# Ranks of the edges in a graph network kernel: key rows brought by a transfer per group, two look-up banks, picks one group later, and no wait of GpSimd for the ranks

## The edit

The row of keys is no longer made by a matmul. A transfer per group copies the 512 keys as int32 from DRAM to all 128 partitions (256 KB, four buffers), and VectorE's compares read them from SBUF. The look-up has two PSUM banks in place of one, `same` has three buffers in place of two, and `pick` and `add_up` come one group later in the order of ScalarE and TensorE. The transfers are issued by ScalarE in the attention layer and by SyncE in the plain-sum layer. In the second half of the plain-sum layer GpSimd waits for the ranks no more; its wait for `laid` stays.

```diff
                 self.keys = [sb(st, f"keys{k}", [EP, CH]) for k in range(2)]
-                self.key_rows = [sb(st, f"key_rows{k}", [2, CH * EP], BF16) for k in range(2)]
-                self.parts = sb(st, "parts", [2, 1, EP], BF16)
+                self.key_wide = [sb(st, f"key_wide{n}", [EP, GR * EP], I32) for n in range(4)]
                 self.wide = [sb(st, f"wide{n}", [NP, 2, GR * EP], BF16)[:, :, :] for n in range(3)] if wide is None else wide
...
                 self.place = [sb(st, f"place{n}", [NP, NB]) for n in range(2 * GROUPS)]
-                self.same = [sb(st, f"same{n}", [EP, GR * EP], BF16) for n in range(2)]
+                self.same = [sb(st, f"same{n}", [EP, GR * EP], BF16) for n in range(3)]
                 self.part = [sb(st, f"part{n}", [NB, GR * EP]) for n in range(2)]
...
                 self.back_ps = bank[:, 512 - GR * BATCH:].rearrange("p (g m) -> p g m", g=GR)
-                self.row_ps = ps(st, "row_ps", [EP, GR * EP])
-                self.look_ps = ps(st, "look_ps", [NB, GR * EP])
+                self.look_ps = [ps(st, f"look_ps{n}", [NB, GR * EP]) for n in range(2)]
                 self.pos_ps = ps(st, "pos_ps", [BATCH, GR * EP])
...
                      "looked", "picked", "rank_counted", "ranked", "pos_out", "pos_back", "pos_kept"))
-                self.keys_in = [K.sem(f"keys_in{k}") for k in range(2)]
+                self.keys_in = [K.sem(f"keys_in{n}") for n in range(4)]
                 self.wide_in = [K.sem(f"wide_in{n}") for n in range(3)]
...
                 return b if last else None
-            def fetch(self, eng, who, r):
-                K.wait(eng, who, self.rowed, GROUPS * (r - 1))
-                at = self.chunk(r) * CH * EP
-                eng.dma_start(self.key_rows[r % 2][:, :], lh_rows[:, at:at + CH * EP]).then_inc(self.keys_in[r % 2], 16)
-            def key_row(self, n):
-                r, q = divmod(n, GROUPS)
-                return self.key_rows[r % 2][:, q * GR * EP:(q + 1) * GR * EP]
...
-            def row(self, pe, n):
+            def fetch(self, eng, who, n):
+                K.wait(eng, who, self.sames, n - 3)
                 r, q = divmod(n, GROUPS)
-                if q == 0:
-                    pe.wait_ge(self.keys_in[r % 2], 16 * (r // 2) + 16)
-                K.wait(pe, "pe", self.sames, n)
-                nc.tensor.matmul(self.row_ps[:, :], self.parts[:, 0, :], self.key_row(n), start=True, stop=True).then_inc(self.rowed, 1)
+                at = (self.chunk(r) * CH + q * GR) * EP
+                eng.dma_start(self.key_wide[n % 4][:, :], on_all(A["src_t"][at:at + GR * EP], EP)).then_inc(self.keys_in[n % 4], 16)
...
                 K.wait(pe, "pe", self.sames, n + 1)
-                nc.tensor.matmul(self.pos_ps[:, :], self.selectb[:, at], self.same[n % 2][:, :], start=False, stop=last).then_inc(self.ranked, 1)
+                nc.tensor.matmul(self.pos_ps[:, :], self.selectb[:, at], self.same[n % 3][:, :], start=False, stop=last).then_inc(self.ranked, 1)
...
                 self.count(pe, 0)
-                self.row(pe, 0)
...
             def group_pe(self, pe, n):
...
                 r, q = divmod(n, GROUPS)
-                more = n + 1 < self.groups
-                K.wait(pe, "pe", self.shown, n + 1, self.placed, (n + GROUPS - 1) // GROUPS, self.picked, n)
-                nc.tensor.matmul(self.look_ps[:, :], self.place[n % (2 * GROUPS)][:, :], self.hot_lo_t[n % 2][:, :], start=True, stop=False)
-                nc.tensor.matmul(self.look_ps[:, :], self.big[:, :], self.hot_hi_t[n % 2][:, :], start=False, stop=True).then_inc(self.looked, 1)
-                if n:
-                    self.add_up(pe, n - 1)
-                if q == 2:
-                    if r and self.ended(r - 1) is not None:
-                        self.turn_back(pe, self.ended(r - 1), r + 1)
-                    if r + 1 < self.chunks:
-                        self.count(pe, r + 1)
-                if more:
-                    self.row(pe, n + 1)
+                K.wait(pe, "pe", self.shown, n + 1, self.placed, (n + GROUPS - 1) // GROUPS, self.picked, n - 1)
+                nc.tensor.matmul(self.look_ps[n % 2][:, :], self.place[n % (2 * GROUPS)][:, :], self.hot_lo_t[n % 2][:, :], start=True, stop=False)
+                nc.tensor.matmul(self.look_ps[n % 2][:, :], self.big[:, :], self.hot_hi_t[n % 2][:, :], start=False, stop=True).then_inc(self.looked, 1)
+                if n > 1:
+                    self.add_up(pe, n - 2)
+                if q == 2 and r + 1 < self.chunks:
+                    self.count(pe, r + 1)
+                if q == 3 and r and self.ended(r - 1) is not None:
+                    self.turn_back(pe, self.ended(r - 1), r + 1)
...
+                self.add_up(pe, self.groups - 2)
                 self.add_up(pe, self.groups - 1)
...
             def pick(self, act, n):
...
                 K.wait(act, "act", self.looked, n + 1, self.ranked, n - 1)
-                nc.scalar.activation(self.part[n % 2][:, :], self.look_ps[:, :], ACT.Relu, bias=self.minus_big[0:NB, 0:1]).then_inc(self.picked, 1)
+                nc.scalar.activation(self.part[n % 2][:, :], self.look_ps[n % 2][:, :], ACT.Relu, bias=self.minus_big[0:NB, 0:1]).then_inc(self.picked, 1)
...
                     self.lift(act, n + 1)
-                self.pick(act, n)
-                if q == 1 and r and self.ended(r - 1) is not None:
+                if n:
+                    self.pick(act, n - 1)
+                if q == 2 and r and self.ended(r - 1) is not None:
                     self.take_pos(act, self.ended(r - 1), r * GROUPS)
...
+                self.pick(act, self.groups - 1)
                 self.take_pos(act, self.at[-1][0], self.groups)
...
-                pair = node_of[0:2, 0:1].to_broadcast([2, EP])
-                c.link(nc.vector.tensor_scalar(self.parts[:, 0, :], pair, 127.0, 1.0, ALU.mult, ALU.add))
                 c.link(nc.vector.tensor_scalar(self.minus_p[:, :], node_of[:, 0:1], -1.0, None, ALU.mult))
...
             def group_dve(self, dve, c, n):
...
                 r, q = divmod(n, GROUPS)
-                same, key = self.same[n % 2], self.keys[r % 2]
+                same, key = self.same[n % 3], self.keys[r % 2]
                 if q == 0:
...
                     dve.wait_ge(self.hots, r + 1)
-                K.wait(dve, "dve", self.rowed, n + 1, self.ranked, n - 1)
+                K.wait(dve, "dve", self.keys_in[n % 4], 16 * (n // 4) + 16, self.ranked, n - 2)
+                rows = self.key_wide[n % 4]
...
                 def same_before(g):
                     at = slice(g * EP, (g + 1) * EP)
-                    return nc.vector.scalar_tensor_tensor(same[:, at], self.row_ps[:, at], key[:, q * GR + g:q * GR + g + 1], before[0:EP, 0:EP],
+                    return nc.vector.scalar_tensor_tensor(same[:, at], rows[:, at], key[:, q * GR + g:q * GR + g + 1], before[0:EP, 0:EP],
                                                           ALU.is_equal, ALU.mult)
...
                 def same_later(g):
                     ahead = same[:, (g + 1) * EP:]
-                    return nc.vector.scalar_tensor_tensor(ahead, self.row_ps[:, (g + 1) * EP:], key[:, q * GR + g:q * GR + g + 1], ahead,
+                    return nc.vector.scalar_tensor_tensor(ahead, rows[:, (g + 1) * EP:], key[:, q * GR + g:q * GR + g + 1], ahead,
                                                           ALU.is_equal, ALU.add)
...
                 act.wait_ge(keys_stored, 32)
-                R.fetch(act, "act", 0)
                 for n in range(3):
+                    R.fetch(act, "act", n)
                     R.widen(act, "act", n)
...
                             R.widen(act, "act", r * GROUPS + q + 3)
-                        if q == 0 and r + 1 < AHEAD:
-                            R.fetch(act, "act", r + 1)
+                            R.fetch(act, "act", r * GROUPS + q + 3)
                 R.end_act(act)
...
                 for r in range(RANKED):
-                    R.fetch(sp, "sp", r)
                     for q in range(GROUPS):
+                        R.fetch(sp, "sp", r * GROUPS + q)
                         R.widen(sp, "sp", r * GROUPS + q)
...
                         if t < MID:
                             K.wait(pool, "pool", counted, EACH * (t - 1))
-                        else:
-                            K.wait(pool, "pool", R.ranked, min(GROUPS * (t - MID - 2) + quarter, GROUPS * RANKED))
```

More of the change, by code:

```diff
@@ L994, in __init__ @@
                 self.back_ps = bank[:, 512 - GR * BATCH:].rearrange("p (g m) -> p g m", g=GR)
-                self.row_ps = ps(st, "row_ps", [EP, GR * EP])
-                self.look_ps = ps(st, "look_ps", [NB, GR * EP])
+                self.look_ps = [ps(st, f"look_ps{n}", [NB, GR * EP]) for n in range(2)]
                 self.pos_ps = ps(st, "pos_ps", [BATCH, GR * EP])
-                (self.ready, self.hots, self.widened, self.lifted, self.shown, self.placed, self.rowed, self.sames, self.looked,
```

(5 more changed lines are left out.)

## The program it belongs to

```python
    edge_index = jnp.stack([src, dst])
    h = jnp.maximum(_layernorm(x, axis=-1), 0.0)
    x = x + _L0_gnn_ref(h, edge_attr3_2x32, src, dst, ...)     # attention over destinations: en = feat_src[src]
    h = jnp.maximum(_layernorm(x, axis=-1), 0.0)
    x = x + _L1_gnn_ref(h, edge_index, 12500)                  # plain sum: segment_sum(h[src], dst)
    h = jnp.maximum(_layernorm(x, axis=-1), 0.0)
    x = x + _L2_gnn_ref(h, edge_index, edge_attr_4, edge_attr_8, 12500, ...)
    h = jnp.maximum(_layernorm(x, axis=-1), 0.0)
    x = x + _L3_gnn_ref(h, edge_index, ...)                    # attention over sources: segments by src
    return x
```

## Where the time went without the edit

| | before |
|---|---|
| time, median of 3 runs | 9877.83 us (9868.28 to 9878.16) |
| time of the profiled execution | 9879.75 us |
| its span in the trace | 9877.6 us |
| PE busy | 4797.7 us (49%) |
| DVE (VectorE) busy | 7739.7 us (78%) |
| ACT (ScalarE) busy | 4076.9 us (41%) |
| POOL (GpSimd) busy | 7206.5 us (73%) |
| mean granted clock | 0.674 |

### Its profile

The page is one execution under the profiler, slowest core; times in us unless marked ns, Lnnn a source line. Parts: engine busy times, 40 slices in busy tenths (PEclk is TensorE's granted clock), DMA queues, the critical chain, the costliest instruction groups (busy, mean ns, idle before and its releaser), DMA issues. The chain is left out here.

```text
span 9877.6 us, 63547 instructions
## 1 busy us (share of the span) xinstructions
PE 4797.7 (49%) x14499; PEld 1698.5 (17%) x14499; DVE 7739.7 (78%) x11138; ACT 4076.9 (41%) x5781; POOL 7206.5 (73%) x7431
## 2 busy tenths in 40 slices
PE   3347000007725777777288888989534444200002
PEld 2322000002212222222022222222211222000002
DVE  8997999668868888888388888888646767588872
ACT  0006444225504777777122222222124444477750
POOL 5777777767777777777677777777677777777767
PEclk6558555558956888878587777777667777655555
DMA  7324667544442333333211111111210111244432
GB/s 260 92 53 122 245 246 254 181 136 165 152 145 53 82 80 82 81 78 80 47 27 29 29 26 28 28 27 28 25 16 22 60 44 44 59 142 140 141 112 54
DMA packets 560372, 917.52 MB, mean 93 GB/s; under 512 B 233401, under 2 KB 418922, under 8 KB 509694
## 3 DMA queue, kind: packets, MB, share of 16 engines
q10 hardware_dynamic: 97032, 462.15, 12.3%
q0 software_dynamic: 234304, 156.53, 10.2%
q1 hardware_dynamic: 228662, 294.79, 9.7%
HBM read 505.87 MB, written 406.95 MB: 92 GB/s over the span
## 5 line engine op out<-in xcount | busy, mean ns | idle before, releaser
L1743 POOL DMA_INDIRECT hs<-tab_h,src_i x3136 | 2986.6, 952 | 1077.4 <-issue 941.2
L1337 POOL DMA_INDIRECT en<-tab_s,src_i x1568 | 1489.3, 950 | 559.0 <-issue 477.3
L2038 PE MATMUL tp_ps<-w_pair,x 128*128 128x512 f32 x1568 | 1143.7, 820 | 216.6 <-DVE prod_b L2176 214.6
L2461 POOL DMA_INDIRECT rows_src<-out_rows,pos x784 | 757.4, 966 | 239.1 <-issue 239.1
L2473 POOL DMA_INDIRECT hs<-tab_h,ptr x784 | 741.1, 945 | 238.9 <-issue 238.9
L839 PE MATMUL turn<-ident,tot 128*2 128x128 f32 x2 | 0.7, 370 | 1260.0 <-DVEq L875 1260.0
L1197 DVE SCALAR_TENSOR_TENSOR same<-row_ps,keys,same 128x384 bf16<-128x384 f32 (+2 forms) x1176 | 565.5, 481 | 28.0
L2173 DVE TENSOR_TENSOR prod_a<-tp_ps,zz 128x768 f32<-128x768 f32 x392 | 374.7, 956 | 271.0 <-PE tp_ps L2039 256.8
L1192 DVE SCALAR_TENSOR_TENSOR same<-row_ps,keys,before 128x128 bf16<-128x128 f32 x1568 | 440.3, 343 | 183.3 <-PE row_ps L1038 165.7
L806 DVE TENSOR_TENSOR_SCAN sheld<-skeep,sheld 128x1088 f32<-128x1088 f32 (+1 forms) x196 | 377.9, 1928 | 244.7 <-ACT sheld L798 244.4
L1078 PE MATMUL look_ps<-hot_lo_t,place 128*98 128x512 f32 x784 | 537.5, 774 | 0.5 <-ACT part L1108 0.5
(11 more groups left out here) (436 smaller groups left out, 13983.3 us busy)
## 6 DMA issues: line engine op xcount, KB each, us to landing
sums<-rows ACTq DMA_DIRECT2D x98, 1088.0 KB, 4.2
wide<-lh_rows SPq DMA_DIRECT2D x336, 256.0 KB
sums<-rows ACTq DMA_DIRECT2D x147, 512.0 KB
ev_rows<-zeros ACTq DMA_DIRECT2D x16, 3136.0 KB
raw<-ev_rows ACTq DMA_DIRECT2D x49, 1024.0 KB, 4.8
r<-in_edge_attr_2x ACTq DMA_DIRECT2D x49, 1024.0 KB, 7.3
y_rows<-r ACTq DMA_DIRECT2D x49, 1024.0 KB, 4.2
y<-y_rows SPq DMA_DIRECT2D x49, 1024.0 KB
```

The costliest lines, as they stand in the source:

```text
L1337: pool.indirect_dma_start(en[s][:, g, :], None, tab_s0, bass.IndirectOffsetOnAxis(ap=src_i[:, p * 2 * CH + g:p * 2 * CH + g + 1], axis=0)) ...
L1743: pool.indirect_dma_start(rows[k][:, g, :], None, tab_h, bass.IndirectOffsetOnAxis(ap=src_i[:, t * CH + g:t * CH + g + 1], axis=0)).then_i ...
L2038: nc.tensor.matmul(o, x2[k][:, a, b * EP:(b + 1) * EP], w3_cols, start=True, stop=False)
L2461: pool.indirect_dma_start(rows_src, bass.IndirectOffsetOnAxis(ap=pos2[s][:, g:g + 1], axis=0), out_rows[s][:, g, :], None).then_inc(sent_r ...
```

## Expected

The prediction took GpSimd's train of indirect gathers, not the ranks, to bound the kernel where the change acts. Its terms summed to minus 0 to 14 us, likeliest minus 2, giving 9,876 us, range 9,862 to 9,895.

## Timing with the edit

New time over old: 1.0034, so close to no change.

The changed kernel takes 9914.88 us (median of 12 runs, 9899.86 to 9933.67) against 9878.33 us of the kernel before (12 runs, 9868.28 to 9899.62): a ratio of 1.0034, with a 95% interval of 1.0025 to 1.0043. It is slower, by about 34 us by the ratio. The profiled execution took 9899.29 us, at the low end of its runs, and 19.5 us more than that of the kernel before.

A forecast was written before the change was run, and what follows sets the result against it.

The forecast's parts named there:

- GpSimd's gathers bound both stages: Attention and plain-sum layers: GpSimd's train of indirect gathers sets the time, not the ranks; 0.95 us each, 0.30 us apart.
- what the ranks save is off the path: Plain-sum layer: VectorE's 94.2 us wait for key rows is off the path; savings move to its 126.5 us chunk wait.
- taking GpSimd's wait for the ranks away gives next to nothing: Plain-sum layer: GpSimd's 46 waits cost 0.30 us each, like ordinary gaps; removing them gives at most a few us.
- the compares keep their own time: VectorE's compares: they keep their shapes and their 0.48 and 0.34 us.
- minus 0 to 14 us: Whole kernel: the summed effect of the change on the time, likeliest minus 2 us.
- Gathers leave their engine at one pace in both layers: GpSimd's gathers, attention and plain-sum layers: expected not to feel the new 256 KB of transfer per group.
- The way to slower that was named: Ranks set the pace if transfer waits or slower compares exceed 2.9 us slack by 1 us on 84 chunks: about 9,960 us.

## Looking back

### Why the prediction was wrong

It said 9,876 us, within 9,862 to 9,895, and gave a slower outcome by over 0.2% a chance of 0.09. The kernel took 9914.88 us against 9878.33, a ratio of 1.0034 (1.0025 to 1.0043).

**The main cause of the measured outcome.** The compares of VectorE now take both tensor inputs from SBUF, and GpSimd's indirect gathers, which set the length of the plain-sum layer, stall behind them. With the new transfers added to the kernel before and the rows still read from PSUM, the kernel took 9893.01 us and the layer's train of gathers was 1960.5 us long, as before.
**That GpSimd's gathers bound both stages was right**, and it is why the price went straight into the time.

**That what the ranks save is off the path was right.** In the attention layer the first scan of the main loop, which follows the ranks, started at 927.7 us instead of 978.8. The layer gained nothing: VectorE's waits for its scan's input rose from 159.1 to 207.7 us, and the layer's last gather started at 2174.8 us in place of 2174.7. In the plain-sum layer VectorE's wait for the key rows went, and its wait for the gathered chunk rose from 126.5 to 168.3 us between 3,250 and 4,750 us.

**That taking GpSimd's wait for the ranks away gives next to nothing was right.** With it put back the changed kernel took 9921.6 us, a ratio of 1.0043 (1.0027 to 1.0058) to the kernel before, against 1.0034 without.

**That the compares keep their own time was right**: 0.48 and 0.35 us. The fault was to stop there.

**The step that failed** is the sum "minus 0 to 14 us". It gave an operand moved from PSUM to SBUF a price only on the engine that reads it, and none on the engine that carries the path. "Gathers leave their engine at one pace in both layers, so I expect them not to feel it" held for the transfers, which it was said of, though the interval of the run that adds them alone leaves them up to 0.2%. The missing term is the stall behind the compares, about +29 us in the profiled execution. The way to slower that was named, ranks that become the pace, did not happen: VectorE still waited for gathered chunks, and more than before.

The sign was there to be read in the trace of the kernel before. In the layer after the plain sum its gathers last up to 1336 ns, and all 95 that start well inside a VectorE operation with two SBUF inputs last over 0.965 us, so the "one pace" did not hold in every layer.

**Why not every overlap costs, and why the losses differ.** A gather pays only for the compare that is running when it starts. By the bounds above, 187 gathers of the changed kernel start so, and 258 where the kernel before reads the rows from SBUF; all gathers of the stretch together exceed 0.944 us each by 31.8 and by 46.1 us. That is where the 28.8 and the 46.0 us of the two trains come from, for the same compares. What places the compares against the gathers in each kernel was not tested. In the attention layer, whose compares changed too, only 15 gathers start so, and its gathers are 1.5 us busier in all.

**What stays open.** The median is 36.6 us higher, and the ratio's interval, 25 to 42 us, holds the train's 28.8 as well. Between the two profiled executions the last gather of the plain-sum layer is 27.2 us later and the end only 19.6, since the next layer's train, which the change does not touch, was 2064.5 us long instead of 2073.1. Over the six kernels profiled it ran from 2064.5 to 2089.0 us. That could fill the gap between the train and the median; one execution of each kernel can't show it.

### What to carry to other kernels

Before moving an operand between PSUM and SBUF, list which other engine works through SBUF at that time and whether it is on the path. Here one operand of a VectorE instruction cost VectorE next to nothing and the kernel 0.5% (0.34% in the changed kernel), because GpSimd issued gathers back to back. When the time grows while every wait shrinks, look at the longest single instruction of the bounding engine, not at its median, and at what was already running when it started.

### What the runs showed of the hardware

- A gather does not slow in proportion to the traffic: with the DMA share at 0.53 instead of 0.36 the median stayed at 944 ns and the train at 1960.5 us.
- A gather that starts while VectorE is inside an instruction with two SBUF inputs is held until that one instruction ends, up to 1.39 us in all. Behind a compare its length was 0.944 us plus what was left of the compare less 0.127 us, in 187 of 187 cases to within 0.005 us. So the longest compare, 0.61 us for 128x384, costs most, and the last 0.12 us of any costs nothing. Of the 195 gathers that overlap a compare in the changed kernel's 3,900 to 4,300 us, 54 last over 0.965 us and the others do not.
- It can be the compare that pays. The 128x128 compare went from a median of 342 ns with rows in PSUM to 346 with rows in SBUF. Of 1,344 in the plain-sum layer of the changed kernel, 36 took over 360 ns, up to 419: behind each of them a gather started within 0.11 us, was not held, and the compare ended 0.32 us after that start. With the rows in PSUM none took over 360 ns.
